# A graph-attention layer on one core: where the indices of two blocks are copied, and the order of the work ahead of the first gathers

### Which function is being tuned?

```python
def reference(x, src, dst, edge_attr_64, W, A):      # x 6250x256, 106250 edges sorted by dst
    h = jnp.maximum(_layernorm(x, axis=-1), 0.0)
    z = h @ W.T                                      # W 256x256
    a_src, a_dst, a_e = A[0, :256], A[0, 256:512], A[0, 512:]
    logits = z[src] @ a_src + z[dst] @ a_dst + edge_attr_64 @ a_e
    e = jax.nn.leaky_relu(logits, 0.2)
    m = jax.ops.segment_max(e, dst, num_segments=N)
    ex = jnp.exp(e - m[dst])
    alpha = ex / jax.ops.segment_sum(ex, dst, num_segments=N)[dst]
    return x + jax.ops.segment_sum(alpha[:, None] * z[src], dst, num_segments=N)
```

### Which lines change?

ScalarE copies the indices of blocks 2 and 3 as its first work behind the flag, and no longer in steps 0 and 1. It makes block 0's one-hots, and the first half of block 1's, ahead of block 0's normalisation. VectorE does all 33 late d dots ahead of block 0's bn_stats (before: ten ahead, one in between, 22 behind), and splits d between two halves of block 0's s dots. In the first part TensorE turns the edge lists behind a group's tiles and not ahead of them, GpSimd takes three s dots of group 1 as well as of groups 2 and 3, casts the second list ahead of group 2's dots, and VectorE's and ScalarE's order of measures, roots and dots is another.

```diff
-    FROM_POOL = 2
+    FROM_POOL = 1
...
+                    pool.wait_ge(uv_bc_kept, 1)
+                    dots(1)
                     cast(1)
-                    pool.wait_ge(uv_bc_kept, 1)
+                    cast(0)
                     dots(2)
-                    cast(0)
                     dots(3)
...
                     for k in range(NS):                              # TensorE
+                        if k + 1 < NS:
+                            one(Step(k))
                         if k == 2:
                             pe.wait_ge(wt_kept, 1)
                             turn_rows(1, 0, turned_rows[1])
...
-                        if k + 1 < NS:
-                            one(Step(k))
...
-                            if j == (7, 7, 5, 2, 0)[k.c] and k.c + 1 < NS:      # ScalarE
+                            if j == (9, 7, 6, 5, 0)[k.c] and k.c + 1 < NS:
                                 root(k.plus(1))
...
-                    for j in range(4):                               # VectorE
+                    measure(2, 0)
+                    roots(1, NS)
+                    for j in range(1, NT):
                         measure(2, j)
-                    roots(1, 2)
+                    spread(2, 3)
                     dots(0)
-                    spread(2, 3)
                     roots(2, 3)
+                    spread(3, 4)
+                    dots(1)
+                    roots(3, 4)
                     dve.wait_ge(wt_turned, 1)
                     nc.vector.tensor_copy(WT[:].rearrange("p a f -> p (a f)"), wt_ps[:]).then_inc(wt_kept, 1)
-                    dots(1)
-                    spread(3, 4)
-                    roots(3, 4)
...
-                def one_hots(k):                                     # ScalarE, behind the flag
+                def one_hots_apart(k):                               # id_now, waits, the three apart
...
+                def one_hots_near(k):                                # wait for d_summed, the three is_dst
...
+                def one_hots(k):
+                    one_hots_apart(k)
+                    one_hots_near(k)
...
-                    if has(k, 2, NW):
+                    if has(k, 2, NW) and (k.i is not None or k.c > 1):
                         indices(k.plus(2))
...
                 def body():
+                    indices(Step(2))
+                    indices(Step(3))
+                    act.wait_ge(one_set, 1)
+                    one_hots(Step(0))
+                    one_hots_apart(Step(1))
                     act.wait_ge(raw_var, 1)
...
-                    act.wait_ge(one_set, 1)
-                    one_hots(Step(0))
                     act.wait_ge(d_split, 1)
                     d_parts(Step(0))
                     d_parts(Step(1))
-                    one_hots(Step(1))
+                    one_hots_near(Step(1))
                     steps(act, one)
...
                     dve.sem_inc(slot_free, 1)                        # VectorE, behind the flag
+                    for n in range(in_slot_1, len(late_d)):
+                        late(n)
+                    dve.wait_ge(d_made, len(late_d))
+                    dve.sem_inc(slot_free, UNROLL - 2)
                     dve.wait_ge(gathered[0], 16 * G)
...
-                    late(in_slot_1)
...
-                    for n in range(in_slot_1 + 1, len(late_d)):
-                        late(n)
-                    dve.wait_ge(d_made, len(late_d))
-                    dve.sem_inc(slot_free, UNROLL - 2)
+                    dve.wait_ge(apart_made, 3)
+                    edge_terms(Step(0))
                     dve.wait_ge(s_side_kept, 1)
-                    for j in range(G):
+                    for j in range(G // 2):
...
-                    dve.wait_ge(raw_s, G)
-                    dve.wait_ge(apart_made, 3)
-                    edge_terms(Step(0))
                     dve.wait_ge(d_turned, 1)
...
                     dve.sem_inc(d_split, 1)
+                    for j in range(G // 2, G):                       # the other s dots
...
+                    dve.wait_ge(raw_s, G)
                     steps(dve, one)
```

More of the change, by code:

```diff
@@ L1474, in body @@
                     dve.sem_inc(d_split, 1)
+                    for j in range(G // 2, G):
+                        dve.wait_ge(raw_h, j + 1)
+                        if j >= 2:
+                            dve.wait_ge(raw_s, j - 1)
+                        nc.vector.tensor_tensor_reduce(product[:, j % 2, :], rows[:, 0, j, 0:F], s_side, 1.0, 0.0,
+                                                       ALU.mult, ALU.add, rows[:, 0, j, S:S + 1]).then_inc(raw_s, 1)
+                    dve.wait_ge(raw_s, G)
                     steps(dve, one)
```

### Where does the old version spend its time?

One profiled execution on the slowest core, in us unless ns is written; L12 is line 12 of the kernel. 1 busy time (PEld: TensorE's weight loads), 2 busy tenths in 40 slices (PEclk: granted clock), 3 DMA queues, 4 the chain that ended last, 5 costly groups with the idle time before them and its releaser, 6 DMA issues.

```text
span 1122.3 us, 16878 instructions
## 1 busy us (share of the span) xinstructions
PE 873.1 (78%) x4810; PEld 701.2 (62%) x4810; DVE 810.6 (72%) x2623; ACT 491.3 (44%) x733; POOL 807.6 (72%) x867
## 2 busy tenths in 40 slices
PE   5504888888888888788788788788788888878687
PEld 4403666666666666676666676676666666766566
DVE  7795786876876776776776776776677677677574
ACT  5647543533533533533543443453453353354331
POOL 7453777777777777777777777777777777777771
PEclk9999899899898889899898889998998998989989
DMA  9774657566566557557556656656656655756641
GB/s 330 268 157 105 186 161 200 157 174 186 155 173 187 155 160 200 154 161 198 157 162 183 171 156 185 176 154 169 192 153 163 198 155 159 201 155 170 188 115 54
DMA packets 173420, 193.00 MB, mean 172 GB/s; under 512 B 124203, under 2 KB 138191, under 8 KB 172882
## 3 DMA queue, kind: packets, MB, share of 16 engines
q0 software_dynamic: 39888, 109.81, 36.4%
q1 hardware_dynamic: 133506, 82.89, 25.4%
HBM read 179.54 MB, written 13.09 MB: 172 GB/s over the span
## 4 chain that ended last, share of the span: by engine, by line
POOL 63%; issue 21%; PE 4%; DVE 3%; ACT 2%; DMA 1%; POOLq 0%; DVEq 0%; SPq 0%; ACTq 0%
POOL gathered_rows L980 63%; PE acc L1022 3%; DVE product L1411 1%; ACT apart L1154 1%; ACT is_dst L1159 1%; DMA d_line<-d_all 1%; DMA gathered_rows<-node_table,index 1%; DVE raw_stats L1420 1%; DMA d_rows<-d_line 0%; PE z_ps L1059 0%; DVE wts L1269 0%; POOLq L61 0%; PE turn_bank L1037 0%; POOLq L975 0%; ACT L1165 0%
## 5 line engine op out<-in xcount | busy, mean ns | idle before, releaser
L980 POOL DMA_INDIRECT gathered_rows<-node_table,index x814 | 772.8, 949 | 279.3 <-issue 263.9
L1022 PE MATMUL acc<-gathered_rows,wts 128*128 128x257 f32 x2758 | 725.4, 420 | 134.2 <-DVE wts L1269 121.6
L1022 PEld LDWEIGHTS acc<-gathered_rows,wts 128*128 128x128 f32 x2758 | 567.2, 211 | 247.7 <-DVE wts L1269 131.2
L1269 DVE TENSOR_SCALAR wts<-held_ps,rel,ex 128x128 f32<-128x128 f32 x1340 | 431.6, 401 | 18.4 <-ACT ex L1165 18.0
L1154 ACT ACTIVATE apart<-dst_bc,id_now 128x2176 bf16<-128x2176 int16 x147 | 184.2, 1315 | 6.0 <-DMA dst_wide<-in_dst 3.0
L1159 ACT ACTIVATE is_dst<-apart,one_col 128x2176 bf16<-128x2176 bf16 x147 | 184.2, 1315 | 2.1
L1165 ACT ACTIVATE ex<-below 128x17 f32<-128x17 f32 x50 | 10.9, 218 | 297.2 <-DVE below L1364 273.8
L1175 ACT ACTIVATE agg<-acc,den 128x256 f32<-128x256 f32 x48 | 22.8, 474 | 240.3 <-DVE den L1282 240.3
L1299 DVE TENSOR_TENSOR r<-gathered_rows,ee 128x17 f32<-128x17 f32 (+2 forms) x50 | 9.5, 189 | 140.4 <-DMA gathered_rows<-node_table,index 140.4
L1343 DVE TENSOR_TENSOR_SCAN fwd<-cut,turn_bank 17x191 f32<-17x191 f32 x50 | 27.0, 540 | 59.0 <-PE turn_bank L1037 59.0
L1246 DVE TENSOR_REDUCE ee<-ef_a 128x17 f32<-128x1088 f32 x49 | 62.0, 1266 | 0.0
(11 more groups left out here) (149 smaller groups left out, 482.3 us busy)
## 6 DMA issues: line engine op xcount, KB each, us to landing
dst_bc<-dst_pad SPq DMA_DIRECT2D x49, 544.0 KB
ef<-in_edge_attr SPq DMA_DIRECT2D x48, 544.0 KB
gathered_rows<-node_table,index POOLq DMA_INDIRECT x814, 2.8
x_now<-in_x SPq DMA_DIRECT2D x48, 128.0 KB
out<-o SPq DMA_DIRECT2D x48, 128.0 KB
x_all<-in_x SPq DMA_DIRECT2D x9, 640.0 KB, 11.8
node_table<-gathered_rows SPq DMA_DIRECT2D x4, 1290.0 KB
dst_wide<-in_dst SPq DMA_DIRECT2D x47, 17.0 KB
```

Source lines behind the costliest of these rows:

```text
L980: pool.indirect_dma_start(out=rows[:, s, j, :], **on_row(table, index[:, s, j:j + 1])).then_inc(done, 16)
L1022: mm = nc.tensor.matmul(acc[:, w.c % 2, 0:F + 1], wts[:, n, :], rows[0:CH, chunk // G % UNROLL, chunk % G, 0:F + 1], start=(n == first), s ...
L1269: ins = nc.vector.tensor_scalar(wts[:, n, :], ids[:, at:at + WN], rel[:, h, b:b + 1], ex[:, h, b:b + 1], ALU.is_equal, ALU.mult)
```

### How long did it take before?

| | before |
|---|---|
| median of 3 runs (lowest, highest) | 1122.15 us (1120.63, 1124.11) |
| the profiled execution's own time, its span | 1123.99 us, 1122.3 us |
| busy: PE, VectorE, GpSimd, ScalarE | 873.1, 810.6, 807.6, 491.3 us |
| chain that ended last | GpSimd 63%, issue 21%, PE 4%, VectorE 3% |
| mean granted TensorE clock | 0.917 |

### Faster or slower?

New time over old: 0.9835, so faster.

| | before | after |
|---|---|---|
| median (lowest, highest) | 1121.79 us (1120.63, 1124.11), 4 runs | 1103.18 us (1103.11, 1104.69), 4 runs |
| span of the profiled run | 1122.3 us | 1101.4 us |
| GpSimd: start of block 1, of block 2, of block 48 | 62.89, 100.37, 1081.09 us | 61.60, 82.87, 1060.76 us |

The changed kernel takes 0.9835 of the time before, with a 95% interval of 0.9817 to 0.9853: 18.6 us less. The forecast was 1104.5 us, from 1101.5 to 1107.5.

What follows compares the result with a forecast made beforehand. GpSimd's gathers were taken to bound the kernel. 1122.15 less 16.1 us for the stall before block 2 and 1.5 us for the first part gave 1104.5 us, range 1101.5 to 1107.5.

Steps and rivals of the forecast that it cites:

- one wait of 16 us for two copies: GpSimd before block 2: its one stall, ending 0.8 us behind ScalarE's index copy, should go; 16.1 us off the path.
- The first part: Work ahead of the flag: flag 1 to 2 us sooner, partly offset by GpSimd's later dots; 1.5 us taken as gain.
- the feared delay of the table stores: GpSimd's own dots end some 2 us later, delaying group 3's store; in the slower case the first gather moves 2.3 us.
- The release of block 4's slot: Slot given back by step 2's first sums: release near 120 us, step 0's exponential some 8 us earlier; needed about 127.
- the room of a step: VectorE's 140.4 us of waits for gathered rows in 50 steps: 2.8 us a step, keeping steps under the gathers' 21.3 us.
- the gain reached the end: Steps from block 4 on: with their room they keep a period under the gathers' 21.3 us, so the gain reaches the end.

### Why was the prediction right, and which step of it was wrong?

**The main cause: one wait of 16 us for two copies.** Before the change GpSimd, whose 814 gathers follow one another to the end, stood still once, 16.41 us ahead of block 2, until ScalarE reached the copy of that block's indices at 99.41 us. With the copies moved to 55.6 us that pause is 0.30 us. The two copies alone, put into the kernel before, took the pause away and gave 1108.87 us against 1121.66 us; the changed kernel without them had a pause of 9.14 us and took 1112.58 us. The prediction read this from the longest pause and from the 0.8 us between the copy and the gather, and it was right: 16.1 us forecast, 16.2 us measured between the starts of blocks 1 and 2.

**The first part: right, with the wrong share of it.** 1.5 us was forecast from work ahead of the flag, and block 1 starts 1.29 us earlier. ScalarE's wait of 1.73 us for the turned tiles became 0.33 us, the flag is written at 51.42 us and not at 52.46, and GpSimd's dots ended only 0.45 us later, so the feared delay of the table stores did not come: the last two were issued 1.04 us earlier (51.59 against 52.63 us). By the trace neither kernel's first gather of block 1 waited for a store; both began 0.85 us behind VectorE's giving back of slot 1. The parts of this stretch were not run one by one.

**The release of block 4's slot: right.** Block 4 was seen as the next that could stall, on the slot that TensorE gives back in step 2. This was forecast near 120 us, some 8 us earlier than before, and needed at 127. TensorE gave it back at 117.2 us, 6.6 us earlier than before, and the gathers of block 4 began at 125.37 us with a pause of 0.3 us. That this mattered is seen with the copies alone: there the slot came back at 127.9 us, step 2 began at 129.45 us, not at 118.86, and block 4 had to wait 2.08 us.

**The step that failed: the room of a step.** The prediction took VectorE's 140.4 us of waiting for gathered rows in 50 steps as 2.8 us of room a step, so that steps would keep up easily. In fact a step that has its rows takes 20.93 us (the mean of steps 2 to 40 after the change, from 118.86 to 914.08 us), against 21.26 us of gathers: 0.3 us of room. The wait for rows was not free time; behind it stood a wait for TensorE, which grew from 59.0 to 178.9 us while the first fell from 140.4 to 14.1. A kernel that leaves out one gather in seventeen, 59 us in all, showed it: the time fell to 1096.35 us, 6.8 us less than with all of them, and the chain that ended last was VectorE and TensorE.

**Why the gain reached the end all the same.** Step 2 began only 7.6 us earlier than before, while the gathers ran 17.5 us earlier, so it began 14.7 us behind the end of its block's gathers. At about 0.3 us a step the steps made this up and were level with the gathers near step 40 of 49; VectorE waited for rows again in steps 44 to 47, and the gathers set the end. That this just sufficed was luck: by the room that the prediction counted on it would have taken about five steps and not some forty. With the index copies alone it did not suffice: the steps began 23.6 us behind their rows, were still 8.4 us behind at step 40, and the kernel took 5.7 us more than with the whole change (by the medians; its four times lie 9.2 us apart). So the other parts of the change pay by starting the steps sooner. On their own, without the copies, they gave 9.1 us: block 1 started 1.1 us earlier, and ScalarE's copy in step 0, and with it block 2, came 8.4 us earlier. The copies alone gave 12.8 us. That makes 21.9 us, and the whole gave 18.6: the two gains overlap and do not add up. How much of the 9.1 us is due to the late dots, the one-hots or the first part was not run.

**How the gather rows are to be read.** A gather's row is 0.95 us long, but the rows of the last gather of block 46, issued at 1058.40 us before the change, let VectorE go on only 6.36 us later; after the change it went on 2.75 us behind the last gather of block 47, issued at 1059.51 us. The chain that ended last has these two pieces, before and then after (start, length, what):

```profile
1058.40 6.36 DMA gathered_rows<-node_table,index
```

```profile
1059.51 2.75 DMA gathered_rows<-node_table,index
```

The Trainium skill says so in its page Perfetto Trace Analysis, section DMA Instruction — SWDGE (GPSIMD): the end that the profiler gives for such a DMA is that of writing descriptors, not of moving the data. The trace agrees. What bounds the kernel is the row of issues on GpSimd, 1.25 us each with the pause and evenly spaced, however long the rows take to land; a pause in it is lost whole as long as the steps can follow.

### What carries over to other kernels?

Where one engine issues the same work back to back to the end, look for its longest pause first, and check what released it by the time between that event and the next issue. Do not take an engine's idle time as room: look at the next wait in its program order, since the time may only move there; the room is the period of what feeds a step, less the step's own period when its input is early. When a supply is moved forward, start its consumers sooner too, or they may need many steps to catch up, here some forty.

### What was not expected of the hardware?

The gathers of the profiled run of before kept a pace of 21.32 us a block, those of the changed kernel 21.26, and those of the two experiments with all gathers went at 21.27 us behind the last stall; over 46 blocks this 0.06 us made 2.8 us, more than the whole gain of the first part. Its cause was not tried.

The kernels also differ in how their times scatter: the kernel before, bound by gathers, lay within 1.2 us in the seven runs beside the experiments (3.5 us in the four beside the result), the one with the index copies alone, whose steps set the end, within 9.2 us in four. That the steps set the end is not enough to explain it, since the kernel that leaves out one gather in seventeen, bound by its steps too, lay within 3.7 us in four.

Steps that had their rows were mostly 20.4 to 20.9 us long, but six of steps 2 to 42 of the changed kernel (3, 9, 18, 26, 34 and 41) took 22.2 to 22.5 us. The granted clock of TensorE tells these apart. Step 18 begins at 453.94 us. From 428.10 to 455.41 us the clock was at its upper level, 2.4 GHz, and TensorE was busy for 22.2 of the 27.3 us; then it was at half of that, 1.2 GHz, for 3.4 us (the figure after the counts of the engines is the share of the full clock):

```profile
428.10:455.41 27.31, 22.18 (x128) 18.16 (x127) 20.09 (x62) 10.18 (x16) 20.64 (x22) 1.00 0.64 172
455.41:458.82 3.41, 3.41 (x10) 2.68 (x9) 0.00 (x0) 0.05 (x1) 2.77 (x3) 0.50 1.12 314
```

```profile
454.63 3.72 PE L1024 MATMUL acc<-gathered_rows,wts 128*128 128x257 f32 x10
```

TensorE's ten sums, behind which VectorE's scan waits, took 3.72 us in this step and 2.34 us in the next, and the scan started 6.25 us behind the step's divisor `den` and not 4.57. In each of the six the clock was at 1.2 GHz from about 1.4 to 4.8 us into the step, and the scan started the same 6.25 us behind `den`. The others had such a stretch, if any, only 9 to 16 us into the step, where TensorE's sums follow VectorE's weights, and they average 20.7 us.
